# A two-layer decoder on eight cores: the maxima of the first attention pairs ahead of the scan, one pair per early step, and work moved between ScalarE, VectorE and GpSimd

## The chip, the cores and the metric

The kernel runs on one Trainium2 chip, the same program on all 8 cores. Every core computes the whole first layer for itself and splits only the last stages, so the cores do not wait for one another inside the stretch that this document is about. The time is the device time of the slowest core in microseconds (us). The engines are TensorE (PE), VectorE (DVE), ScalarE (ACT), GpSimd (POOL) and SyncE (SP), whose queue issues all transfers here. TensorE's clock has two levels, 1.2 and 2.4 GHz; the profile gives the granted clock as a share of the higher one.

## What is computed

Two decoder layers on x of 4 batches x 256 tokens x 256. The stretch in question is the first layer, where two independent pieces of work run interleaved: a causal self-attention with ternary weights, and a selective state-space scan. In short:

```
x = x + attn(layernorm(x))        # 16 heads of 16, causal softmax, B = 4, S = 256
    q, k, v = bitlinear(...)      # ternary weights, 8-bit activations
x = x + mamba(ctx, layernorm(x))  # d_inner 256, d_state 16
    u  = silu(conv(ctx))
    dt = softplus(dt_proj(x_proj(u)) + b)
    h[n,t] = exp(-dt[t]*exp(A_log[n])) * h[n,t-1] + dt[t]*u[t]*B[n,t]
    y[t]   = D*u[t] + sum_n C[n,t]*h[n,t]
x = x + ffn(layernorm(x))         # ternary, quantised relu^2
# second layer: attention, cross-attention with the context, mixture of experts
```

## The kernel before

All engines' programs are written out by hand in one function, with named semaphores (`ev("...")`); the order in the text is the order on the engine. Everything between about 60 and 240 us is one loop of 32 steps, `for m in range(2 * NS)`, which every engine has. A step m is one state n = m // 2 on one half of the tokens (two batches, 2 x 128 channels x 512 tokens, as 128 x 1024).

**The scan in a step.** POOL's `scan_inputs(m)` multiplies DTU (dt times u) with a row of B into `DBU` (in the rows `scan_mem`). ACT's `decay(m)` writes exp(-dt A) into the PSUM banks `decays`, of which there is one copy, so that decay(m + 1) waits for scan(m). DVE's `scan(m)` (L1103) runs the recurrence into `ST` (in the rows `DA`), DVE's `read_out(m)` (L1111) multiplies by the C row, which PE spreads with `c_rows(m)` into bank 5, into `PROD`; POOL's `sum_states(m)` (L540) adds PROD to `Y`. Y starts as D*u, which POOL writes at L551.

**The attention in a step.** There are 32 pairs of heads (8 pairs x 4 batches), in groups of 4 (`GP`). Pair s is in the step that the table `PAIRS_AT` gives it, mostly m = s + 2. First the maxima: PE's `scores(n)` writes scores of pair n into bank 1 (the "full" half, 128x512) and bank 0 (the "part" half, 128x256), DVE's `maxima(n)` reduces them (L1092, L1095) into `MX`. Since there is one set of banks, scores(n) waits for maxima(n - 1). The maxima run ahead: steps 0, 1 and 2 have two pairs each (0 and 1, 2 and 3, 4 and 5), later steps m have pair m + 3, to pair 31 in step 28. For a group of four, `max_parts` (ACT) and `max_rows` (PE) turn the maxima into three bf16 rows each (parts 0, 1 and 2 of `MR`), going back and forth; this "turnover" is in steps 5, 9, 13, 17, 21, 25 and 29, and for group 0 in step 2. Then PE's `scores_t(s)` computes the scores transposed, less the maxima, in banks 2 and 3; ACT's `exponentials(s)` write `PX` (in the rows `PRT`); PE's `values(s)` multiplies with V into bank 4; for every second pair ACT's `heads_out` (`OT`), PE's `heads_turned` and DVE's `attention_out(g)` (L1122, L1123) finish the heads. values(s) of an even s waits for attention_out(s // 2 - 1).

**Order in a step.** DVE: scan(m), read_out(m), maxima, attention_out. PE: c_rows(m), values(s - 1), scores, scores_t(s), with max_rows between. ACT: max_parts 0 and 1 at a turnover (or heads_out), decay(m + 1), max_parts 2, exponentials, and then a piece of rounding FFN weights (`ternary`, 16 pieces, from step 4 to step 24). POOL: sum_states(m), scan_inputs(m + 2). Step 29 has two pairs, 27 and 28, step 30 has 29 and 30, step 31 has 31.

**Before the loop** DVE forms dt (softplus, with the rounding error of 1 + exp(-|x|) taken back in): L1067 rounds 1 + T2 and takes 1 off, L1069 negates A, L1072 the error, L1076 and L1080 add error and logarithm, L1083 and L1084 multiply dt by u. At the same time ACT's `high_parts` and POOL's `low_parts` (L515) split queries and keys in two parts of fewer bits, SP writes the parts to DRAM (`split_out`, called by `parts_out`, six transfers a batch) and reads them back stacked (`stacks(v)`, two pairs each, five transfers). stacks(0) and (1) are issued after batches 0 and 1 have been written out. stacks(2) and (3) need zeroed buffers, which POOL's memsets (L560 to L563) make inside step 0 of its loop, after all parts have been written.

**After the loop** SP loads the cross-attention's weights `wkv` over the place of a stacks buffer, once scores_t(31) is done (`st_mm`), and PE's `context(0)` waits for them.

## Time and profile before

| | us |
|---|---|
| median of 3 runs (438.11 to 438.82) | 438.79 |
| the profiled execution: time | 439.57 |
| its span, core 2, the slowest | 437.9 |
| the cores' spans | 427.8 to 437.9 |
| busy on core 2: PE, DVE, ACT, POOL | 343.8, 307.0, 230.6, 220.2 |

The profiled execution's own time is 1.67 us above the span of its slowest core and 0.78 us above the median. All positions below are us from the start of core 2's span. In a row of the time-ordered view the columns are start, duration, engine, line, operation, output <- inputs, shapes, count, and in brackets the idle time of the engine just before and what ended it. A row with a count above 1 covers several instructions one after another.

### The profile page before, as it was taken

What the parts mean: (1) busy time and instruction counts of PE and PEld (TensorE: products, weight loads), DVE (VectorE), ACT (ScalarE), POOL (GpSimd) and SP (SyncE); (2) the same over time, 40 slices, a digit from 0 to 9 for tenths busy, and PEclk for the clock granted to TensorE, in tenths of its full rate; (3) what the DMA queues carried; (4) which work ended last, traced back from release to release, by engine and by line L of the source; (5) the groups of instructions that cost most, each with busy time, mean ns of one, the idle gap of its engine ahead of it and who ended that gap; (6) DMA issues with size and microseconds to landing.
All of it is one profiled execution on the core that took longest, in us unless ns stands there. A gap on an engine that the chain in (4) does not pass through costs nothing. (4 is left out here: it accounts for less than half of the span.)

```text
span 437.9 us, 5705 instructions; the slowest of 8 cores (427.8 to 437.9 us)
## 1 busy us (share of the span) xinstructions
PE 343.8 (79%) x1959; PEld 228.1 (52%) x1959; DVE 307.0 (70%) x562; ACT 230.6 (53%) x484; POOL 220.2 (50%) x170
## 2 busy tenths in 40 slices
PE   5998713797778878778675577889688998999997
PEld 2443312455445445445342234568467877896665
DVE  1989988589998989999936476799964213734322
ACT  2557912256665656575542167899544434662221
POOL 7560969959999898999943001057500000000000
PEclk9789955579997989899869596999998979899999
DMA  8903476323433434254004202200379322000000
GB/s 207 295 4 100 150 215 163 124 64 109 130 110 91 113 92 133 80 125 127 9 1 103 88 1 88 105 1 1 135 276 310 145 90 103 1 0 0 2 0 12
DMA packets 16270, 42.74 MB, mean 98 GB/s; under 512 B 2505, under 2 KB 7634, under 8 KB 14962
## 3 DMA queue, kind: packets, MB, share of 16 engines
q1 hardware_dynamic: 16242, 42.39, 31.6%
q8 instruction: 15, 0.25, 0.2%
q14 instruction: 13, 0.11, 0.1%
HBM read 37.99 MB, written 4.39 MB: 97 GB/s over the span
## 5 line engine op out<-in xcount | busy, mean ns | idle before, releaser
L540 POOL TENSOR_TENSOR Y<-Y,PROD 128x1024 f32<-128x1024 f32 x32 | 75.5, 2360 | 20.5 <-DVE PROD L1111 20.4
L1103 DVE TENSOR_TENSOR_SCAN DA<-decays,scan_mem 128x1024 f32<-128x1024 f32 x32 | 73.0, 2280 | 5.4 <-issue 3.0
L530 POOL TENSOR_TENSOR scan_mem<-DTU,QTC 128x1024 f32<-128x1024 f32 x32 | 75.6, 2364 | 1.2 <-DVE DTU L1084 1.2
L569 POOL TENSOR_TENSOR ny<-nv,halves_down 128x4 f32<-128x4 f32 (+1 forms) x8 | 7.2, 900 | 119.0 <-DVE nv L971 118.9
L685 ACT ACTIVATE decays<-UD,A 128x510 f32<-128x510 f32 x64 | 41.4, 678 | 35.8 <-DVE DA L1103 29.9
L1349 PE MATMUL bank<-PRT,ATTN 128*17 128x256 f32 (+1 forms) x256 | 28.4, 342 | 23.6 <-ACT PRT L707 13.3
L1349 PE MATMUL bank<-KST,QST 128*128 128x128 f32 (+1 forms) x128 | 30.8, 356 | 18.6 <-DVE MX L1095 12.8
L1111 DVE TENSOR_TENSOR PROD<-DA,bank 128x1024 f32<-128x1024 f32 x32 | 39.1, 1221 | 2.9
L1349 PEld LDWEIGHTS bank<-KST,QST 128*128 128x128 f32 x128 | 23.8, 231 | 26.8 <-DVE MX L1095 13.4
L1349 PEld LDWEIGHTS bank<-PRT,ATTN 128*17 128x17 f32 x256 | 12.0, 98 | 39.4 <-ACT PRT L707 33.6
L1349 PE MATMUL bank<-QST,KST 128*128 128x512 f32 x64 | 29.5, 461 | 0.0
L1092 DVE TENSOR_REDUCE MX<-bank 128x2 f32<-128x512 f32 x32 | 21.9, 685 | 7.5 <-PE bank L1349 7.5
L705 ACT ACTIVATE PRT<-bank 128x512 f32<-128x512 f32 x32 | 18.8, 588 | 11.1 <-PE bank L1349 10.6
L1349 PE MATMUL bank<-MR,SEL 128*128 128x128 bf16 (+1 forms) x128 | 22.7, 262 | 0.0
L697 ACT ACTIVATE MR<-bank 24x256 bf16<-24x256 f32 x24 | 9.0, 374 | 25.6 <-PE bank L1349 25.6
L1349 PE MATMUL bank<-BC,SEL 128*128 128x512 bf16 x32 | 13.3, 416 | 10.3 <-DVE PROD L1111 8.9
L1349 PE MATMUL bank<-causal,identb 128*128 128x256 bf16 x64 | 21.0, 328 | 0.0
L1349 PE MATMUL bank<-identf,MXR 128*24 128x128 f32 x96 | 18.8, 331 | 2.2 <-ACT MR L697 1.7
L1349 PE MATMUL bank<-identb,causal 128*128 128x256 bf16 x64 | 19.4, 302 | 0.0
L962 DVE BATCH_NORM_STATS2 stats<-X 128x6 f32<-128x256 f32 x32 | 11.1, 413 | 9.3 <-DMA X<-x_dram 9.1
L1349 PE MATMUL bank<-CFR,XN 128*128 128x512 f32 x64 | 16.4, 401 | 1.5 <-DVE XN L1178 1.5
L1338 DVE TENSOR_TENSOR PRT<-QTC,bank 128x384 f32<-128x384 f32 x8 | 4.4, 554 | 18.8 <-ACT QTC L925 18.8
(346 smaller groups left out, 866.2 us busy)
## 6 DMA issues: line engine op xcount, KB each, us to landing
QTC<-rows_b SPq DMA_DIRECT2D x16, 512.0 KB, 5.0
QST<-q_parts SPq DMA_DIRECT2D x64, 64.0 KB, 1.9
KST<-k_parts SPq DMA_DIRECT2D x16, 256.0 KB, 3.2
WEA<-we_dram SPq DMA_DIRECT2D x4, 768.0 KB, 8.9
QK<-wkv_dram SPq DMA_DIRECT2D x1, 2048.0 KB, 10.6
WQ<-wq_dram SPq DMA_DIRECT2D x1, 2048.0 KB, 8.2
UD<-wo_dram SPq DMA_DIRECT2D x1, 2048.0 KB, 8.9
X<-x_dram SPq DMA_DIRECT2D x1, 1024.0 KB, 7.4
```

The costliest lines, as they stand in the source:

```text
L530: pool.tensor_tensor(DBU[:, half].rearrange("p (k n) -> p k n", k=KD), DTU[:, :, cs], BROW[:, i % 2, cs].unsqueeze(1).broadcast_to([P, KD, ...
L540: pool.tensor_tensor(ys, ys, PROD[:, m % 2].rearrange("p (k b) l -> p k (b l)", k=KD), ALU.add).then_inc(ev("y_acc"), 1)
L569: pool.tensor_tensor(ny[:, t0:t0 + tiles], nv[:, t0:t0 + tiles], halves_down[:, 0:tiles], ALU.pow).then_inc(ev("root"), 1)
L685: ins = act.activation(DAP[:, 2 * k:2 * k + 2, 1:], DT[:, k, half * 512:half * 512 + 512].rearrange("p (b l) -> p b l", b=2)[:, :, 1:], AC ...
L697: act.activation(MR[PART:PART + 6 * GP, g % 2, :], bank[O_BANK][PART:PART + 6 * GP, 0:S], ACT.Copy).then_inc(ev("mr"), 1)
L705: act.activation(PX[:, s % 2, 0:2 * S], bank[KT0_BANK][:], ACT.Exp).then_inc(ev("exp0"), 1)
L962: ins = dve.bn_stats(stats[:, t, :], X[:, t, :])
L1092: dve.tensor_reduce(MX[:, g % 2, 1, 2 * u:2 * u + 2], bank[1][:].rearrange("p (j k) -> p j k", j=2), AX.X, ALU.max, negate=True)
L1103: dve.tensor_tensor_scan(ST.rearrange("p g l -> p (g l)"), decays[:], DBU[:, m % 2], 0.0, ALU.mult, ALU.add).then_inc(ev("scan"), 1)
L1111: dve.tensor_tensor(PROD[:, m % 2].rearrange("p (k b) l -> p k b l", k=KD), ST.rearrange("p (k b) l -> p k b l", k=KD), bank[C_BANK][:].re ...
L1338: own(dve.tensor_tensor(HE[:, g % 2, :], SG[:, g % 2, :], bank[3 + 2 * (g % 2)][:, 0:GW], ALU.mult))
L1349: return pe.matmul(o, l, r, start=start, stop=stop)
```

## The change

- `MAXIMA_AT` replaces the rule for the maxima: pairs 0 and 1 ahead of the loop, then 2, 3, 4 in steps 0, 1, 2, pairs 5 and 6 in step 3, pair 7 in step 4, m + 3 from step 5 on. Pair 1 has banks 3 and 2 of its own, and doesn't wait for pair 0.
- ACT's turnover: decay(m + 1) stands ahead of part 1, and the exponentials ahead of part 2. The ternary pieces are spread from step 4 to step 31, none in the step ahead of a turnover (but 4 and 8).
- scan_inputs(0) waits only for the first token half of DTU, which DVE now makes in three pieces.
- The start of Y (D*u) moves from POOL to ACT, behind decay(0). POOL's memsets for stacks 2 and 3 move ahead of its loop and wait for the queries' parts only; SP writes the queries of all batches ahead of the keys of batches 1 to 3, and stacks(0) follows the first batch's six transfers and the second's queries.
- The rounding of 1 + T2 and the negation of A move from DVE to ACT; DVE's subtraction takes the 1 off.
- attention_out(13) and (14) move behind scan(30) and scan(31).
- SEL (selector matrix) is written out by ACT and not by POOL; its four small sums go to the front of POOL's program.

```diff
+MAXIMA_AT = [[2], [3], [4], [5, 6], [7]] + [[m + LEAD - OFF] if m + LEAD - OFF < NPAIR else [] for m in range(5, 2 * NS)]
+SCORE_BANKS = ((1, 0), (KT1_BANK, KT0_BANK))
...
-            parts_out(0)
-            parts_out(1)
+            queries_out(0)
+            keys_out(0)
+            queries_out(1)
             sp.wait_ge(ev("parts0"), 16 * 6)
             sp.wait_ge(ev("zero"), 1)
             stacks(0)
             stacks(1)
-            parts_out(2)
-            parts_out(3)
+            queries_out(2)
+            queries_out(3)
+            for b in range(1, B):
+                keys_out(b)
             b_row(2)
-            sp.wait_ge(ev("parts0"), 16 * 12)
-            sp.wait_ge(ev("parts1"), 16 * 12)
             sp.wait_ge(ev("zero"), 2)
             sp.wait_ge(ev("dt_sum"), KD)
             stacks(2)
             stacks(3)
+            sp.wait_ge(ev("k_parts"), 16 * 12)
...
+            pool.wait_ge(ev("dt_first"), 1)
+            scan_inputs(0)
             pool.wait_ge(ev("dt_ready"), 2)
-            scan_inputs(0)
             scan_inputs(1)
-
-            for k in range(KD):
-                own(pool.tensor_scalar(Y[:, k, :], U[:, k, :], pch[:, k, TAPS + 1:TAPS + 2], 1.0, ALU.mult, ALU.mult))
+            pool.wait_ge(ev("dbu"), 2)
+            pool.wait_ge(ev("q_parts"), 16 * 6)
+            own(pool.memset(QSR[2][64:, 0].bitcast(F32), 0.0))
...
+            act.wait_ge(ev("sel"), 1)
+            act.activation(SEL[:], comb[:].unsqueeze(2).broadcast_to([P, 2 * NS, P]), ACT.Copy).then_inc(ev("sel"), 1)
             act.wait_ge(load["w0"], whole["w0"])
...
+            act.activation(A2[:], A2[:], ACT.Copy, scale=-1.0).then_inc(ev("a_exp"), 1)
...
             high_parts(0)
+            act.wait_ge(ev("dt_exp"), 1)
+            act.activation(T1, T2, ACT.Identity, bias=onesf[:, 0:1]).then_inc(ev("dt_round"), 1)
             high_parts(1)
...
             decay(0)
+            for k in range(KD):
+                ins = act.activation(Y[:, k, :], U[:, k, :], ACT.Copy, scale=pch[:, k, TAPS + 1:TAPS + 2])
+            ins.then_inc(ev("y_init"), 1)
...
                     if turnover:
                         max_parts(g, 0)
-                        max_parts(g, 1)
...
                     if turnover:
-                        max_parts(g, 2)
+                        max_parts(g, 1)
                     if s >= 0:
                         for kt in range(2):
                             exponentials(s, kt)
-                if m >= 4 and m % 4 != 1 and done < 16:
+                    if turnover:
+                        max_parts(g, 2)
+                if m >= 4 and (m % 4 > 1 or m in (4, 8)):
...
-            dve.tensor_scalar(T1, T2, 1.0, 1.0, ALU.add, ALU.subtract).then_inc(ev("dt_round"), 1)
-            dve.wait_ge(ev("a_exp"), 1)
-            dve.tensor_scalar(A2[:], A2[:], -1.0, None, ALU.mult).then_inc(ev("a_neg"), 1)
...
-                ins = dve.tensor_tensor(T1[:, k], T2[:, k], T1[:, k], ALU.subtract)
+                ins = dve.scalar_tensor_tensor(T1[:, k], T1[:, k], 1.0, T2[:, k], ALU.subtract, ALU.subtract)
...
+            for n in range(2):
+                maxima(n)
             for m in range(2 * NS):
                 scan(m)
+                if m >= 30:
+                    attention_out(m - 17)
                 read_out(m)
-                for n in (range(2 * m, 2 * m + 2) if m < 3 else (m + LEAD - OFF,)):
...
+                for n in MAXIMA_AT[m]:
+                    maxima(n)
+                if m <= 28:
...
-                if n:
+                if n > 1:
                     pe.wait_ge(ev("mx"), n)
```

How the order changes, at three places. First VectorE from the products DTU to the second scan. bank1 and bank0, bank3 and bank2 hold the scores of a pair, scan_mem the scan's inputs. Before:

```order
L1083 TENSOR_TENSOR DTU<-UD 128x512 [waits dt_sum]
L1084 TENSOR_TENSOR DTU<-UD 128x1024
L1103 SCALAR_TENSOR_TENSOR DA<-decays,scan_mem 128x1024 [waits cm,da,dbu]
L1111 TENSOR_TENSOR PROD<-DA,bank5 128x1024 [waits y_acc,scan,c_mm]
L1092 TENSOR_REDUCE MX<-bank1 128x2 [waits s_mm]
L1095 TENSOR_REDUCE MX<-bank0 128x2 [waits s_mm]
L1092 TENSOR_REDUCE MX<-bank1 128x2 [waits s_mm]
L1095 TENSOR_REDUCE MX<-bank0 128x2 [waits s_mm]
L1103 SCALAR_TENSOR_TENSOR DA<-decays,scan_mem 128x1024 [waits cm,da,dbu]
```

And after:

```order
L1094 TENSOR_TENSOR DTU<-UD 128x512 [waits dt_sum]
L1095 TENSOR_TENSOR DTU<-UD 128x512
L1097 TENSOR_TENSOR DTU<-UD 128x512
L1106 TENSOR_REDUCE MX<-bank1 128x2 [waits s_mm]
L1109 TENSOR_REDUCE MX<-bank0 128x2 [waits s_mm]
L1106 TENSOR_REDUCE MX<-bank3 128x2 [waits s_mm]
L1109 TENSOR_REDUCE MX<-bank2 128x2 [waits s_mm]
L1117 SCALAR_TENSOR_TENSOR DA<-decays,scan_mem 128x1024 [waits cm,da,dbu]
L1125 TENSOR_TENSOR PROD<-DA,bank5 128x1024 [waits y_acc,scan,c_mm]
L1106 TENSOR_REDUCE MX<-bank1 128x2 [waits s_mm]
L1109 TENSOR_REDUCE MX<-bank0 128x2 [waits s_mm]
L1117 SCALAR_TENSOR_TENSOR DA<-decays,scan_mem 128x1024 [waits cm,da,dbu]
```

Two pairs of maxima stand ahead of the first scan, and one pair follows it where there were two.

Second, ScalarE at a turnover, the one of step 9. MXR holds the group's maxima, MR their parts, decays the next step's factors (two instructions), PRT the exponentials. Before:

```order
L694 ACTIVATE MXR<-MX 128x48 [waits mx]
L697 ACTIVATE MR<-bank 24x256 [waits t_mm] x2
L685 ACTIVATE decays<-UD,A 128x2x255 [waits scan]
L685 ACTIVATE decays<-UD,A 128x2x255
L697 ACTIVATE MR<-bank 24x256 [waits t_mm]
L705 ACTIVATE PRT<-bank 128x512 [waits o_mm,st_mm]
L707 ACTIVATE PRT<-bank 128x256 [waits st_mm]
```

And after:

```order
L705 ACTIVATE MXR<-MX 128x48 [waits mx]
L708 ACTIVATE MR<-bank 24x256 [waits t_mm]
L696 ACTIVATE decays<-UD,A 128x2x255 [waits scan]
L696 ACTIVATE decays<-UD,A 128x2x255
L708 ACTIVATE MR<-bank 24x256 [waits t_mm]
L716 ACTIVATE PRT<-bank 128x512 [waits o_mm,st_mm]
L718 ACTIVATE PRT<-bank 128x256 [waits st_mm]
L708 ACTIVATE MR<-bank 24x256 [waits t_mm]
```

The decays are behind one MR row instead of two, and the last MR row is behind the exponentials.

Third, VectorE in the last steps. rden and XN are attention_out. Before, from step 29's scan on:

```order
L1103 SCALAR_TENSOR_TENSOR DA<-decays,scan_mem 128x1024 [waits cm,da,dbu]
L1111 TENSOR_TENSOR PROD<-DA,bank5 128x1024 [waits y_acc,scan,c_mm]
L1122 RECIPROCAL rden<-bank4 128x8 [waits o_t]
L1123 TENSOR_TENSOR XN<-bank4,rden 128x2x64 [waits own_v]
L1103 SCALAR_TENSOR_TENSOR DA<-decays,scan_mem 128x1024 [waits cm,da,dbu]
L1111 TENSOR_TENSOR PROD<-DA,bank5 128x1024 [waits y_acc,scan,c_mm]
```

And after, from step 30's scan on:

```order
L1117 SCALAR_TENSOR_TENSOR DA<-decays,scan_mem 128x1024 [waits cm,da,dbu]
L1136 RECIPROCAL rden<-bank4 128x8 [waits o_t]
L1137 TENSOR_TENSOR XN<-bank4,rden 128x2x64 [waits own_v]
L1125 TENSOR_TENSOR PROD<-DA,bank5 128x1024 [waits y_acc,scan,c_mm]
L1117 SCALAR_TENSOR_TENSOR DA<-decays,scan_mem 128x1024 [waits cm,da,dbu]
```

scan(30) no longer stands behind attention_out(13), and the same holds for scan(31) and attention_out(14).

## Rows read from the trace of the kernel before

**Rows 1.** The view of the cores, the slowest: span, mean granted clock of TensorE.
```profile
core 2: 437.9 us, clock 0.884
```

**Rows 2.** The chain that ended last, end of the loop (start, duration, what).
```profile
233.41 1.98 PE bank L1349 x16
235.41 10.59 DMA QK<-wkv_dram
```

**Rows 3.** Page, costliest groups: busy us, mean ns of one, idle before.
```profile
L540 POOL TENSOR_TENSOR Y<-Y,PROD 128x1024 f32<-128x1024 f32 x32 | 75.5, 2360 | 20.5 <-DVE PROD L1111 20.4
L1103 DVE TENSOR_TENSOR_SCAN DA<-decays,scan_mem 128x1024 f32<-128x1024 f32 x32 | 73.0, 2280 | 5.4 <-issue 3.0
```

**Rows 4.** Time-ordered view, VectorE, 46 to 67 us, up to the first scan.
```profile
46.61 2.11 DVE L1067 TENSOR_SCALAR DA<-PROD 128x2048 f32<-128x2048 f32 x1
...
49.81 3.42 DVE L1072 TENSOR_TENSOR DA<-PROD,DA 128x1024 f32<-128x1024 f32 x2
53.27 4.37 DVE L1076 TENSOR_TENSOR UD<-UD,DA 128x1024 f32<-128x1024 f32 x2
57.67 3.30 DVE L1080 TENSOR_TENSOR UD<-UD,Y 128x1024 f32<-128x1024 f32 x2
...
66.36 2.29 DVE L1103 TENSOR_TENSOR_SCAN DA<-decays,scan_mem 128x1024 f32<-128x1024 f32 x1 [2.45 <-POOL scan_mem L530]
```

**Rows 5.** Time-ordered view, GpSimd, 54 to 69 us.
```profile
54.32 4.44 POOL L515 TENSOR_TENSOR QK<-QK,PRT 128x512 fp32r<-128x512 f32 x2
...
63.98 4.63 POOL L530 TENSOR_TENSOR scan_mem<-DTU,QTC 128x1024 f32<-128x1024 f32 x2 [1.16 <-DVE DTU L1084]
```

**Rows 6.** Time-ordered view, SyncE's queue: the first transfer of stacks(0).
```profile
54.93 1.90 SPq L361 DMA_DIRECT2D QST<-q_parts  x4
```

**Rows 7.** Time-ordered view, VectorE, steps 0 to 6.
```profile
72.01 0.69 DVE L1092 TENSOR_REDUCE MX<-bank 128x2 f32<-128x512 f32 x1 [1.12 <-PE bank L1349]
...
79.53 2.28 DVE L1103 TENSOR_TENSOR_SCAN DA<-decays,scan_mem 128x1024 f32<-128x1024 f32 x1
...
85.76 0.69 DVE L1092 TENSOR_REDUCE MX<-bank 128x2 f32<-128x512 f32 x1 [2.64 <-PE bank L1349]
...
88.85 2.28 DVE L1103 TENSOR_TENSOR_SCAN DA<-decays,scan_mem 128x1024 f32<-128x1024 f32 x1
...
98.96 2.28 DVE L1103 TENSOR_TENSOR_SCAN DA<-decays,scan_mem 128x1024 f32<-128x1024 f32 x1
...
103.40 2.28 DVE L1103 TENSOR_TENSOR_SCAN DA<-decays,scan_mem 128x1024 f32<-128x1024 f32 x1
...
108.28 2.28 DVE L1103 TENSOR_TENSOR_SCAN DA<-decays,scan_mem 128x1024 f32<-128x1024 f32 x1
```

**Rows 8.** Time-ordered view, TensorE: c_rows(14), behind a turnover.
```profile
143.54 0.61 PE L1349 MATMUL bank<-BC,SEL 128*128 128x512 bf16 x1
```

**Rows 9.** Windows: busy us of PE, PEld, DVE, ACT, POOL, granted clock, DMA.
```profile
70.00:80.00 10.00, 5.61 (x20) 3.67 (x20) 7.66 (x11) 1.58 (x4) 9.69 (x8) 0.50 0.39 85
...
90.00:100.00 10.00, 8.49 (x64) 4.99 (x62) 9.08 (x11) 6.01 (x13) 6.93 (x3) 0.85 0.29 79
```

**Rows 10.** Time-ordered view, VectorE: after two turnovers, and in step 29.
```profile
142.04 2.29 DVE L1103 TENSOR_TENSOR_SCAN DA<-decays,scan_mem 128x1024 f32<-128x1024 f32 x1 [1.02 <-issue]
...
146.40 0.69 DVE L1092 TENSOR_REDUCE MX<-bank 128x2 f32<-128x512 f32 x1 [0.76 <-PE bank L1349]
...
214.99 2.28 DVE L1103 TENSOR_TENSOR_SCAN DA<-decays,scan_mem 128x1024 f32<-128x1024 f32 x1
...
225.20 0.21 DVE L1122 RECIPROCAL rden<-bank 128x8 f32<-128x8 f32 x1 [6.62 <-PE bank L1519]
```

**Rows 11.** Time-ordered view, ScalarE: exponential of dt, MR part 2 in step 13, decay(31).
```profile
41.26 1.91 ACT L655 ACTIVATE PROD<-DA 128x2048 f32<-128x2048 f32 x1
...
143.64 0.37 ACT L697 ACTIVATE MR<-bank 24x256 bf16<-24x256 f32 x1 [1.69 <-PE bank L1349]
...
227.96 1.30 ACT L685 ACTIVATE decays<-UD,A 128x510 f32<-128x510 f32 x2 [0.81 <-DVE DA L1103]
```

80 lines of the change are left out of this document (40 added, 40 removed).

## The prediction

> **What bounds the kernel now.** I read the cores first. Core 2 is the slowest [rows 1], and it is the profiled one, so its positions are used throughout. Then the chain that ended last, at the place where the loop of 32 steps ends: scores_t(31), in a run of PE work that ends at 235.4, releases the transfer of wkv, 10.59 us long, and nothing but that transfer stands between the loop and what follows [rows 2]. So the rest of the kernel begins when scores_t(31) is done, and whatever brings this forward by a us brings the end forward by a us, since all that follows (wkv, the projections, the second layer) hangs on it in the same way as before. The question is thus when scores_t(31) is done.
>
> Who sets the pace inside the loop is in VectorE's rows. From scan 5 on a step without attention_out takes 4.44 us (98.96 to 103.40) and one with it 4.88 (103.40 to 108.28) [rows 7]. In these rows DVE has no idle time in brackets, so it is the bound. Two steps make 9.32, and the 24 steps from scan 5 (98.96) to scan 29 (214.99) would take 12 x 9.32 = 111.84; they take 116.03 [rows 7, 10]. The 4.19 us between are waits at turnovers: 1.02 ahead of scan 14 and 0.76 in it [rows 10], the like in two later turnovers. GpSimd is next to the bound: two operations a step, some 2.36 us each with the few hundredths that they overlap [rows 3], so 4.66 to 4.72 a step against DVE's mean of 4.66.
>
> Before scan 5 the steps are longer. Scan 0 begins at 66.36, after 2.45 us of waiting for POOL's inputs [rows 4], scan 5 at 98.96: 32.6 us for five steps, where five of DVE's plain ones would be 22.6. At the other end, DVE waits 6.62 us for attention_out(13) and has scan 30 behind it in its queue [rows 10].
>
> **Until scan 0.** DVE's L1067 begins at 46.61. It and L1069 go to ACT. DVE's first remaining operation began at 49.81 [rows 4]. ACT's rounding of 128x2048 is costed by its exponential of the same shape, 1.91 us [rows 11]; it can begin when ACT has split the first half of queries and keys, about 45.3, so DVE goes on at 47.3, 2.5 us sooner. Not all of that is kept. L1072 to L1080 are six operations, which took 1.71 (3.42 for two) to 2.2 us each while POOL's low_parts ran, to 58.76 (54.32 + 4.44) [rows 4, 5], and 1.1 behind that (the last of L1080's 3.30 for two). Moving 2.5 us to the front puts 2.5 / 2.2 = 1.1 further operations beside POOL, and they cost 1.1 us each less at the end: 1.3 us sooner. Bounds: 0.4, if the new scalar_tensor_tensor blocks more than the tensor_tensor did, and 3.3, if the operation taken away gives POOL its 0.8 us back as well and nothing is lost. I take 1.3, because both of its prices are rows of the same kind of operation.
>
> Here a rule of the Trainium skill can be held against the rows, "SBUF — State Buffer", section "Who interferes with whom": VectorE with two SBUF inputs and a reading GpSimd instruction exclude each other for a whole instruction. The 2.2 us beside POOL against 1.1 alone agree. By the rule the new form, which also has two SBUF inputs, is no cheaper, and DVE and POOL alternate strictly; counted so, the gain would be 1.1 and not 1.3.
>
> Behind it, the inputs of scan 0 now need only DTU's first half. POOL's two scan inputs took 4.63 us [rows 5]; the first could begin about 0.9 sooner but runs beside DVE's last DTU piece, for a net 0.5. DVE however now has two pairs of maxima there, 2 x 1.05, and they fill the 2.45 us of waiting [rows 4] and the 0.5. So scan 0 is 1.3 sooner, at 65.06, with pairs 0 and 1 done. This wants their scores in time: SP had issued all twelve transfers of two batches before stacks(0) at 54.93 and did not wait for a landing there [rows 6]; four key transfers of batch 1 (2.7 us of issue) now come later. stacks(0) can go at 52.4 to 54.9, the scores at 57.6 to 60.1, and DVE asks for them at about 62.8. This is cover of 2.7 us or more; without it each us of lateness would be a us on scan 0.
>
> SEL on ACT (two such pieces as the 1.91 us one [rows 11], 3.8) lies in ACT's wait for the weights, which is 5.7 us long, and POOL's four small sums put off the first transposes by 0.9 with PE waiting anyway for the context: nothing. Y's start on ACT (2.2 us) lies behind decay(0), while ACT waits for scan 0: nothing. It frees POOL, whose memsets take its place.
>
> **Steps 0 to 4.** With two pairs a step took 6.59: the second pair waits 1.12 for PE [rows 7] since the banks are one set. Now steps 0 and 1 have one pair, 4.44 each. Step 2 holds max_rows of the first group, and its maxima begin 6.23 after its scan (79.53 to 85.76 [rows 7]); 2.64 of this is the wait, for a chain of ACT and PE that starts at the scan's end and is unchanged. One pair then takes 0.93 (4.44 less the 3.51 at which maxima begin when nothing waits), so step 2 is 7.16. Scan 3: 65.06 + 8.88 + 7.16 = 81.1, against 88.85: 7.7 sooner. Step 3 gives back: it has pairs 5 and 6. 3.51, a wait for scores(5) behind values(0) on PE of about 1.1, 0.93, 1.12 for the second pair, 0.93: 7.6. Step 4 is a plain 4.88. Scan 5 at 93.6 against 98.96: 5.4 sooner. Stacks 2 and 3 have to keep up: their zeroes come at about 69.2 and no longer from within step 0, SP is through with all keys at 68.7, the data are there at 74.5 and scores(4) asks at 79.1. ACT's first MXR waits for all keys, landed by about 72, and is due at 74.
>
> **Steps 5 to 28.** decay(m + 1) ahead of part 1 takes away the waits of a turnover of the kind of the 1.02. What is late next is PE's c_rows, at half clock: c_rows(14) ended at 144.15 [rows 8], and DVE would want it at 143.4, so 0.75 of that turnover stays. The 0.76 in step 14 came from values(11), behind exponentials that stood behind MR's part 2 at 143.64 [rows 11]; these now come first, and it goes. At the other two slow turnovers c_rows was in time (163.3 and 183.2). Kept of 4.19: about 1.0. Gain 3.2, with 1.5 and 4.2 as bounds. POOL must hold 4.66 for this; it does so in before where nothing waits, with 0.7 us in hand.
>
> **The tail.** scan 30 leaves the queue behind attention_out(13) and can run at once, 6 us sooner than 225.65; decay(31), at 227.96 [rows 11], no longer holds up the exponentials of pair 29. The chain that stays is the attention's own: turnover 7, then pairs 27 to 31, each through ACT and PE. In it the part-2 row moves behind the exponentials (0.8 sooner for values(27)), and the 1.30 of decay(31) leaves the way of pair 29 but partly returns behind pair 28. Together 1.35, bounds 0.5 and 2.5. The last two ternary pieces (0.7 each) lie in ACT's waits.
>
> **Sum.** 5.4 + 3.2 + 1.35 = 9.95, say 9.9. From 439.57 this gives 429.7, and from the median, 0.78 lower, **428.9 us**.
>
> **Rivals.** (a) *The clock holds the gain down.* PE's clock was half (0.50) from 70 to 80, with 5.61 us of PE work in ten, and rose only after the dense stretch that began at 84.7, within 90 to 100 (0.85) [rows 9]. With one pair a step PE is emptier in steps 0 to 2 and the dense part is shorter. If the clock rises only in step 5, values(1) and the second heads are late: 1.2 us at scan 5. And if turnovers stay as PE-bound as after step 13, only 1.5 is kept there and 0.5 in the tail: 5.4 - 1.2 + 1.5 + 0.5 = 6.2, less 1 for more contention before scan 0, so 5.2: 433.6. The Trainium skill, "TensorE: Matmul & The Clock Gate", section "What's actually happening", has an idle array fall to 1.2 GHz and return to 2.4 GHz only once it is kept busy. By that rule a stretch thinned out costs clock, which speaks for this rival; the 0.50 with 5.61 us busy agrees. Against it: the same dense run (scores(4), scores_t(0), values(0), scores(5)) is still there. (b) *More is gained*: 3.3 before scan 0 instead of 1.3 and all 4.2 of the waits: 7.4 + 4.2 + 1.35 = 12.95, 425.8; with 2.5 in the tail 424.7. Core 0's waits at turnovers are longer than core 2's, so it would not become the slowest. (c) *The start is won and lost again to POOL*: at 4.72 a step over 24 steps POOL takes 113.3 [rows 3], 0.5 above the 112.8 that DVE is left with, and the gain is 9.4: 429.4, which is inside the forecast's own range. (d) *Slower.* A step's PE work is about 4.7 us at mixed clock but about 6.5 at half: values 1.48, scores 1.6, scores_t 2.1, c_rows 0.6, a transposition 0.7. If the new spacing leaves PE at half clock through ordinary steps, each costs 6.5 - 4.66 = 1.85, and from the sixth of the 24 on (9.9 / 1.85 = 5.4) the kernel is slower; with eight it is 438.79 - 9.9 + 14.8 = 443.7. Against it: steps between turnovers keep their work and their density.
>
> **How the numbers follow.** Forecast 0.62, own range 426.6 to 431.3 (rival c is in it). (a) 0.20. (b) 0.12. (d) 0.03. No change within 0.2%, with all gains hidden by something unseen, 0.03. Range 425.4 to 433.8: it takes in (b) but for its far end, and (a) by half, which leaves out some 0.2. A difference under 0.2% of this kernel can't be told from none. Faster 0.94, same 0.03, slower 0.03.
>
> **What would show it.** Of the profiled core: scan 0 some 1.3 us sooner and behind two pairs of maxima, with no idle time ahead of it for POOL; 4.44 from scan 0 to 1 and to 2; about 7.2 for step 2 with a wait near 2.6; about 7.6 for step 3; scan 5 near 93.6; from scan 5 to 29 about 113; scan 30 right behind read_out(29). Wrong would be: idle time ahead of maxima(0) (stacks late), ahead of scan 2 (POOL), half clock in steps 6 to 8, or a wkv transfer that begins later than 226.

## The result and the profile after

The changed kernel takes **425.62 us** (median of 4 runs, 424.71 to 426.57) beside 438.81 for the kernel before on the same chip: a ratio of 0.9691, 95% interval 0.9648 to 0.9734, so 13.2 us less (11.7 to 15.4). Forecast were 9.9 us and 428.9, with 425.4 as the low end. 0.9691 of the 438.79 that stands ahead of the prediction is 425.2, just below that end. The profiled execution took 425.07 us. On some of the chips used for the experiments, part of the cores took some 16 us longer in most executions of every kernel, that before included, so the experiments compare the mean span of the other cores. The view of the cores, for core 2 [rows 1] and for the slowest:

```profile
core 2: 423.0 us, clock 0.912
core 7: 423.4 us, clock 0.908
```

Core 2 lost 14.9 us of its span. Its VectorE rows say where (time-ordered view, 60 to 93 us; first column the start):

```profile
63.91 2.29 DVE L1117 TENSOR_TENSOR_SCAN DA<-decays,scan_mem 128x1024 f32<-128x1024 f32 x1 [0.38 <-POOL scan_mem L537]
...
68.36 2.28 DVE L1117 TENSOR_TENSOR_SCAN DA<-decays,scan_mem 128x1024 f32<-128x1024 f32 x1
...
73.27 2.29 DVE L1117 TENSOR_TENSOR_SCAN DA<-decays,scan_mem 128x1024 f32<-128x1024 f32 x1 [0.39 <-POOL scan_mem L537]
75.66 1.22 DVE L1125 TENSOR_TENSOR PROD<-DA,bank 128x1024 f32<-128x1024 f32 x1
80.44 0.69 DVE L1106 TENSOR_REDUCE MX<-bank 128x2 f32<-128x512 f32 x1 [3.56 <-PE bank L1367]
...
81.38 2.28 DVE L1117 TENSOR_TENSOR_SCAN DA<-decays,scan_mem 128x1024 f32<-128x1024 f32 x1
...
88.05 2.28 DVE L1117 TENSOR_TENSOR_SCAN DA<-decays,scan_mem 128x1024 f32<-128x1024 f32 x1
...
92.93 2.28 DVE L1117 TENSOR_TENSOR_SCAN DA<-decays,scan_mem 128x1024 f32<-128x1024 f32 x1
```

Scan 0 stands at 63.91 (66.36 before [rows 4]), with two pairs of maxima done ahead of it and 0.38 us of waiting where 2.45 were. Scan 5 stands at 92.93 (98.96 [rows 7]). Steps 0 to 4 last 4.45, 4.91, 8.11, 6.67 and 4.88 us. The same view from 204 us on (214.99, 225.20 and 225.65 before [rows 10]), and the chain at the end of the loop [rows 2]:

```profile
204.75 2.28 DVE L1117 TENSOR_TENSOR_SCAN DA<-decays,scan_mem 128x1024 f32<-128x1024 f32 x1
...
208.47 2.29 DVE L1117 TENSOR_TENSOR_SCAN DA<-decays,scan_mem 128x1024 f32<-128x1024 f32 x1
211.89 0.21 DVE L1136 RECIPROCAL rden<-bank 128x8 f32<-128x8 f32 x1 [1.12 <-PE bank L1538]
```

```profile
219.28 1.99 PE bank L1367 x16
221.26 0.02 issue
221.28 10.20 DMA QK<-wkv_dram
```

From scan 5 to scan 29 it is 111.82 us: on this core the 4.19 us of waits at turnovers are gone altogether. Scan 30 follows read_out(29) at once. And the transfer of wkv begins 16.53 us behind scan 29, where it began 20.42 behind it. Below, this last distance is called the **tail**. Behind the transfer's start nothing has changed much (202.5 us before, 201.7 after on core 2).

All terms, for core 2 and as the mean over the eight cores of the two profiled executions:

| term | forecast | core 2 | mean of 8 cores |
|---|---|---|---|
| until scan 0 | 1.3 | 2.45 | 2.12 |
| scan 0 to 5 | 4.1 | 3.58 | 3.80 |
| waits, scan 5 to 29 | 3.2 | 4.21 | 3.72 |
| tail | 1.35 | 3.89 | 2.81 |
| sum | 9.9 | 14.1 | 12.45 |

So in the mean two terms are right to within about 0.5 us, and the forecast fell short at the tail and ahead of scan 0. What stands out at the tail is TensorE's clock. Two windows of core 2, before and after (us, then busy us of PE, PEld, DVE, ACT, POOL, granted clock, DMA share, GB/s):

```profile
215.00:225.00 10.00, 7.41 (x41) 4.05 (x41) 3.49 (x3) 3.56 (x8) 8.30 (x4) 0.54 0.00 1
```

```profile
205.00:215.00 10.00, 7.22 (x62) 4.52 (x64) 7.65 (x7) 5.66 (x12) 8.74 (x5) 1.00 0.01 2
```

Turnover 7 lies in both. On core 2 it ran mostly at 1.2 GHz before (0.54 in the window) and at 2.4 GHz after (1.00). The same pieces of it in TensorE's time-ordered view, first of before, then of after:

```profile
216.63 1.05 PE L1349 MATMUL bank<-identf,MXR 128*24 128x128 f32 x4 [0.52 <-ACT MR L697]
...
219.88 1.05 PE L1349 MATMUL bank<-identf,MXR 128*24 128x128 f32 x4
...
222.50 1.48 PE L1349 MATMUL bank<-PRT,ATTN 128*17 128x256 f32 x8 [1.36 <-ACT PRT L707]
```

```profile
206.34 0.62 PE L1367 MATMUL bank<-identf,MXR 128*24 128x128 f32 x4 [0.53 <-ACT MR L708]
...
208.71 0.62 PE L1367 MATMUL bank<-identf,MXR 128*24 128x128 f32 x4 [0.51 <-ACT MR L708]
...
210.09 0.84 PE L1367 MATMUL bank<-PRT,ATTN 128*17 128x256 f32 x8 [0.66 <-ACT MR L708]
```

From the first of these rows to values(27) it is 5.87 us before and 3.75 after, and the matmuls themselves take 1.05 against 0.62 and 1.48 against 0.84. The new order is in that distance too, since values(27) no longer stands behind exponentials that wait for part 2. Two theories follow. **O**: the new order made the tail short and was priced too low. **K**: the order is worth what was forecast, and the rest is the clock.

### The profile page after: what moved, and what is told of

It is laid out like the page before. It is cut to its first block, busy times and chain, and to the rows that moved or that the text cites. A ratio compares the mean times of both kernels' runs of the same rounds, so it can differ in the third digit from the quotient of the medians.

```text
span 423.4 us, 5707 instructions; the slowest of 8 cores (419.4 to 423.4 us)
## 1 busy us (share of the span) xinstructions
PE 338.8 (80%) x1959; PEld 225.1 (53%) x1959; DVE 301.7 (71%) x561; ACT 239.9 (57%) x489; POOL 214.8 (51%) x167
## 4 chain that ended last, share of the span: by engine, by line
PE 30%; DVE 10%; ACT 8%; DMA 2%; issue 2%; POOL 1%; ACTq 0%; DVEq 0%
PE bank L1367 22%; PE decays L1367 4%; DMA QK<-wkv_dram 2%; DVE rm L1221 2%; ACT sqj L790 2%; PE decays L1731 1%; DVE UD L1226 1%; ACT ATTN L784 1%; ACT PROD L805 1%; PE bank L1690 1%; PE bank L1821 1%; ACT XN L818 1%; ACT QK L854 1%; PE decays L1892 1%; DVE XN L1196 1%
## 5 line engine op out<-in xcount | busy, mean ns | idle before, releaser
L547 POOL TENSOR_TENSOR Y<-Y,PROD 128x1024 f32<-128x1024 f32 x32 | 75.5, 2358 | 11.5 <-DVE PROD L1125 11.4
L537 POOL TENSOR_TENSOR scan_mem<-DTU,QTC 128x1024 f32<-128x1024 f32 x32 | 76.1, 2379 | 0.6 <-DVE DTU L1095 0.6
L1367 PE MATMUL bank<-KST,QST 128*128 128x128 f32 (+1 forms) x128 | 29.9, 350 | 11.9 <-DMA KST<-k_parts 8.7
L1367 PE MATMUL bank<-QST,KST 128*128 128x512 f32 x64 | 28.6, 447 | 0.0
L716 ACT ACTIVATE PRT<-bank 128x512 f32<-128x512 f32 x32 | 18.8, 587 | 12.4 <-PE bank L1367 12.1
L1367 PE MATMUL bank<-BC,SEL 128*128 128x512 bf16 x32 | 13.5, 423 | 12.1 <-DVE PROD L1125 12.1
L1367 PE MATMUL bank<-identb 128*128 128x512 bf16 x55 | 16.5, 452 | 2.3 <-POOL identb L462 2.3
```

The source lines that it names most:

```text
L537: pool.tensor_tensor(DBU[:, half].rearrange("p (k n) -> p k n", k=KD), DTU[:, :, cs], BROW[:, i % 2, cs].unsqueeze(1).broadcast_to([P, KD, ...
L547: pool.tensor_tensor(ys, ys, PROD[:, m % 2].rearrange("p (k b) l -> p k (b l)", k=KD), ALU.add).then_inc(ev("y_acc"), 1)
L716: act.activation(PX[:, s % 2, 0:2 * S], bank[KT0_BANK][:], ACT.Exp).then_inc(ev("exp0"), 1)
L1367: return pe.matmul(o, l, r, start=start, stop=stop)
```

## Experiments

The runs fell on five chips, in groups of two to four kernels. The column "us against before" is the mean span of the cores without the 16 us, over all executions, less that of the kernel before on the same chip (433.1 to 434.7, for after the profiled execution of before; uncertain by about 0.5 us, for x8_ctx and x9_start8 1.0). The other columns are stretches of the profiled execution. Up to the transfer of wkv nothing of the 16 us is in them, and they are means over eight cores. "Clock behind scan 29" is the granted clock of the 10 us from scan 29 on. For the two kernels of this case:

| kernel | us against before | scan 0 | scan 0 to 5 | waits 5 to 29 | clock behind scan 29 | tail |
|---|---|---|---|---|---|---|
| before | 0 | 64.96 | 32.20 | 4.31 | 0.64 | 20.12 |
| after | -12.1 | 62.84 | 28.40 | 0.59 | 0.86 | 17.31 |

**The two reorders alone, in the kernel before (b3_tail_both):**

```diff
@@ ACT, loop: at a turnover
                         max_parts(g, 0)
-                        max_parts(g, 1)
...
                     if turnover:
-                        max_parts(g, 2)
+                        max_parts(g, 1)
                     if s >= 0:
                         for kt in range(2):
                             exponentials(s, kt)
+                    if turnover:
+                        max_parts(g, 2)
@@ DVE, loop
                 scan(m)
+                if m >= 30:
+                    attention_out(m - 17)
...
+                if m <= 28:
                     for s in PAIRS_AT[m]:
```

> The kernel before with two edits of the change alone, both at turnovers and at the end of the loop: decay(m + 1) and the exponentials between the parts of the maxima, and attention_out(13) and (14) put behind scan 30 and scan 31. Nothing is changed ahead of step 5. The forecast priced these two at 3.2 + 1.35 = 4.6 us. Theory O (order: the two reorders bring what the trace of after shows behind step 5, 4.2 + 4.3 us on core 2, at whatever clock): 7.5 to 8.5 us below before, scan 29 to scores_t(31)'s end 16.5 us (20.4 in before). Theory K (clock: more than the forecast came only because TensorE ran at full clock in turnover 7, and this comes from the changed early steps): 4.0 to 5.0 us below before, with the granted clock behind scan 29 still near 0.55 on most cores and 19 us or more from scan 29 to scores_t(31)'s end.

**The clock alone (b4_fill29):**

```diff
                 c_rows(m)
+                if m == 29:
+                    pe.wait_ge(ev("mx"), NPAIR)
+                    keep_clock(4, 1)
```

> The kernel before with four matmuls more of 128x512 bf16 in TensorE's idle time behind c_rows(29) (written to a bank that nothing reads any more), some 0.9 us of work at full clock in a gap of 1.1 us. It keeps the array busy just before turnover 7, whose clock was 0.50 on core 2. Theory K (the clock of turnover 7 is what made the tail long): granted clock above 0.8 in the 10 us behind scan 29 on most cores, 2 to 3 us below before. Theory O (only the order matters): within 0.5 us of before. If the four matmuls only come late and hold no clock: 0 to 1 us above before.

**Either reorder undone in the changed kernel:** ScalarE's order at turnovers (a1_turn), and attention_out(13) and (14) (a2_tail). The diffs are the two pieces of b3_tail_both, reversed.

> The changed kernel with ScalarE's order at turnovers as before: parts 0 and 1 of the maxima, then decay(m + 1), then part 2, then the exponentials. Both theories expect the waits at turnovers back (4.2 us over 24 steps were there on core 2 of before, 0.0 are left in after). Theory O: 4.2 for these and about 1.5 in the tail, 5 to 6 us above after. Theory K: if the waits come from a clock that is low at turnovers and the clock is higher now, 1 to 3 us above after.

> The changed kernel with attention_out(13) and (14) back in steps 29 and 30, in front of scan 30 and scan 31. The forecast gave this edit and the order at turnover 7 together 1.35 us. Theory O: scan 30 waits again for attention_out(13) and decay(31) lies again behind it, in front of pair 29's or 30's exponentials: 1.3 to 2.5 us above after. Theory K: 0.5 us above after or less, while the granted clock behind scan 29 stays near that of after (0.83 to 1.0).

| kernel | us against before | scan 0 to 5 | waits 5 to 29 | clock behind scan 29 | tail |
|---|---|---|---|---|---|
| b3_tail_both | -5.7 | 32.20 | 0.60 | 0.73 | 18.04 |
| b4_fill29 | -2.0 | 32.26 | 5.09 | 0.96 | 18.07 |
| a1_turn | -5.3 | 28.61 | 3.41 | 0.59 | 20.33 |
| a2_tail | -9.0 | 28.49 | 0.56 | 0.85 | 18.04 |

The four matmuls in the idle time of step 29 leave the order as it was, and the tail is 2.05 us shorter, which theory O can't explain. TensorE's rows of b4_fill29, core 3:

```profile
212.06 1.04 PE L1349 MATMUL bank<-identb 128*128 128x512 bf16 x4 [0.54 <-DVE MX L1095]
...
214.41 0.62 PE L1349 MATMUL bank<-identf,MXR 128*24 128x128 f32 x4 [0.54 <-ACT MR L697]
```

Sorted by each core's granted clock behind scan 29, the tails form a table in which both effects can be read (cores with a clock between these levels are left out):

| order of | clock 1.00 | 0.83 | 0.66 | 0.52 to 0.56 |
|---|---|---|---|---|
| before, b4_fill29, b5_sel, b6_round, b7_selround | 17.2 to 17.9 | | 19.8 to 20.1 | 20.1 to 21.3 |
| a1_turn | | | | 20.1 to 21.3 |
| a2_tail | 17.35 | 18.0 to 18.1 | 19.24 | |
| after, b3_tail_both | 16.5 | 17.3 to 17.4 | 18.4 | 19.5 to 19.6 |

Down a column the order is worth 0.7 to 1.4 us at full clock and 0.5 to 1.8 at half. Along a row the clock is worth 3.0. So the second half of theory K stands: the order brought about what was forecast (1.35), and the further 1.5 to 2.5 came with the clock. Where the clock came from, theory K had wrong. For b3_tail_both it expected a clock still near 0.55, since the changed early steps were to have raised it, and 4.0 to 5.0 us below before. The clock rose to 0.73 without them, and the run lies 5.7 below, between both theories. With the old early steps in the changed kernel it is 0.76 (a6_maxima, below). What goes with it is ScalarE's order: the mean clock behind scan 29 is 0.54 to 0.64 in the five kernels with ScalarE's old order and no filling (before, a1_turn, b5_sel, b6_round, b7_selround), and 0.73 to 0.90 in the nine with the new order and no filling there. Why is not shown: core 2's rows just ahead of turnover 7 have the same idle times, 0.8 and 1.07 us, before and after.

a2_tail lies 1.9 to 3.1 us above the changed kernel (-12.1 and, below, -10.9), but only 0.4 to 0.7 of this is the tail. Its scan 0 came at 64.07, 1.2 us later than in after, on a chip where six of its cores had a clock of 0.81 there.

The waits from scan 5 to 29 go with ScalarE's order, 4.3 to 0.6 in b3_tail_both and back to 3.4 in a1_turn, which lies 5.6 to 6.8 us above the changed kernel (2.8 of it these waits, 3.0 the tail). But the clock is a condition of them. For each of the six turnovers from step 5 to 25, take the granted clock from its scan to 1 us behind the next scan, and the waits of the four steps from there. In before these waits are 0.3 us or less wherever that clock was 1.00, 0.8 to 1.6 where it was 0.72 to 0.75, and 1.9 to 2.1 where it was 0.56 to 0.58. Core 6 had 1.00 at all six and lost 0.29 us in all. In after they are nothing at 1.00 and at 0.69, and 1.2 at 0.57 to 0.59. So the old order cost next to nothing at full clock, and the new one bears a lower clock better. What is left is of the kind that the forecast named, c_rows late behind a turnover at half clock (after, core 1, VectorE, in step 14):

```profile
136.57 1.22 DVE L1125 TENSOR_TENSOR PROD<-DA,bank 128x1024 f32<-128x1024 f32 x1 [1.05 <-PE bank L1367]
```

**Ahead of scan 0: SEL back on GpSimd (a3_sel), the rounding back on VectorE (a7_round),** beside the changed kernel as it is (a4_after). The diff of a3_sel:

```diff
@@ POOL
+            pool.tensor_scalar(SEL[:], comb[:].unsqueeze(2)..., 1.0, 1.0, ALU.mult, ALU.mult
+                               ).then_inc(ev("sel"), 1)
@@ ACT
-            act.activation(SEL[:], comb[:].unsqueeze(2)..., ACT.Copy).then_inc(ev("sel"), 1)
```

and of a7_round:

```diff
@@ ACT
-            act.activation(T1, T2, ACT.Identity, bias=onesf[:, 0:1]).then_inc(ev("dt_round"), 1)
@@ DVE
+            dve.tensor_scalar(T1, T2, 1.0, 1.0, ALU.add, ALU.subtract).then_inc(ev("dt_round"), 1)
```

In a3_sel the four small sums go back too, and in a7_round the negation of A and the two subtractions.

> The changed kernel as it is, as the baseline of this chip for the edits beside it. Expected, from its own trace and from the edits of it on another chip: scan 0 between 62 and 64 on average over the cores, 28.3 us from scan 0 to scan 5, at most 1.2 us of waits from scan 5 to 29, and from scan 29 to scores_t(31)'s end 16.5 us where the granted clock behind scan 29 is 1.0, 17.3 where it is 0.83, 19.5 where it is near 0.54. Some 12 us below before on cores whose clock is not disturbed.

> The changed kernel with SEL's 3.6 us copy back on GpSimd, and the four small sums back behind the convolution's weights. The forecast priced this part at nothing, since it lies in ScalarE's wait for the weights. Theory N (nothing): scan 0 within 0.3 us of the changed kernel's on average over the cores. Theory S (what came more than forecast ahead of scan 0, 2.1 us on average against 1.3, was the copy: VectorE's first operation on it took 3.60 us in before, as long as the copy beside it on GpSimd, and 0.17 in after): scan 0 is 0.8 to 1.6 us later. From scan 0 on both expect the same as in the changed kernel.

> The changed kernel with the rounding of exp(dt) and the sign of A back on VectorE, and the tensor_tensor subtraction in place of the scalar_tensor_tensor. The forecast priced this at 1.3 us ahead of scan 0, bounds 0.4 and 3.3. With SEL's copy priced at nothing the whole forecast gain ahead of scan 0 was this. If it is right: scan 0 is 1.3 us later on average over the cores than in the changed kernel (62.7 over four profiled executions of it), so near 64.0. If the gain came from SEL's copy instead (1.5 us measured when it goes back): 63.2 or less.

And each alone, and both, in the kernel before (the same pieces, with + and - exchanged):

> The kernel before with SEL's copy on ScalarE and the four small sums ahead of the convolution's weights, nothing else of the change. VectorE's first DTU product began at 59.5 us on average over the cores in three profiled executions of kernels whose start is that of before, and at 57.5 to 58.5 where SEL and the rounding are both moved. Theory A (the two add up, 0.5 here and 1.5 there, as the forecast's separate terms would have it): 59.0. Theory M (each gain is kept only if the other is there, since a chain of VectorE and one of GpSimd and TensorE end close together ahead of scan 0): 59.3 to 59.5, nothing. Theory S (SEL's 3.6 us alone bring the most): 58.0 to 58.4.

> The kernel before with the rounding of exp(dt) and the sign of A on ScalarE, nothing else of the change. Forecast: 1.3 us ahead of scan 0, so the first DTU product at 58.2 on average. Theory A: 58.1 to 58.3. Theory M: 59.0, since only 0.5 was kept in the changed kernel without SEL's move. In either case scan 0 follows the product at the distance of before, 5.4 us, and the rest is unchanged.

> The kernel before with both moves to ScalarE, nothing else of the change. If nothing else in the change touches the stretch up to the first DTU product: 57.5 to 58.0, as in the changed kernel. If the new order of the key transfers on SyncE has a part in it (fewer transfers beside VectorE's and GpSimd's work there): 58.3 or later. Time 1 to 2 us below before.

| kernel | us against before | scan 0 | first DTU product | tail, clock |
|---|---|---|---|---|
| a4_after | -10.9 | 62.90 | 57.69 | 17.69, 0.79 |
| a3_sel | -10.9 | 64.23 | 59.02 | 17.59, 0.81 |
| a7_round | -12.0 | 64.80 | 59.60 | 17.12, 0.90 |
| b5_sel | -0.2 | 65.90 | 60.55 | 20.83, 0.54 |
| b6_round | -0.6 | 63.98 | 58.62 | 19.51, 0.64 |
| b7_selround | -1.3 | 65.28 | 59.93 | 20.31, 0.57 |

Taken as means, as the expectations take them, these contradict each other: SEL's move costs 1.0 in one place and gains 1.3 in another. The cores tell more. On some cores TensorE ran at a granted clock of 0.81 through this whole stretch (a4_after, core 2, 20 to 30 us), on others at 1.00 (core 5):

```profile
20.00:30.00 10.00, 10.00 (x32) 4.59 (x31) 8.21 (x26) 6.32 (x9) 6.68 (x13) 0.81 0.05 16
```

```profile
20.00:30.00 10.00, 9.93 (x40) 4.82 (x39) 9.65 (x29) 7.22 (x9) 6.68 (x13) 1.00 0.08 25
```

TensorE has no idle time left on the first kind. From the start of the convolution to the first DTU product the first kind takes 48.9 to 49.2 us, with SEL's copy on either engine. The second kind takes 45.2 to 46.1 with it on ScalarE (five cores of a4_after; the sixth, with a late context, 47.5) and 47.2 to 47.6 with it on GpSimd (four cores of a3_sel). There VectorE stands while GpSimd copies; VectorE's row and GpSimd's in a3_sel, core 2:

```profile
12.87 3.81 DVE L962 TENSOR_SCALAR ni<-nv 128x8 int32<-128x8 int32 x1
```

```profile
12.80 3.60 POOL L497 TENSOR_SCALAR SEL<-comb 128x4096 bf16<-128x4096 f32 x1
```

The kernel before had the same (a tensor_tensor of 128x8 took 3.60 us beside it). The other instructions of that size take 0.17. The Trainium skill ("SBUF — State Buffer", section "Who interferes with whom") has whoever comes second blocked for the whole instruction, not slowed. By that rule VectorE loses all of the 3.6 us, and the row of 3.81 us agrees. So the term of zero for SEL was wrong where TensorE is at full clock, by 1.8 us. Alone in the kernel before it brought nothing; no core of b5_sel had full clock throughout, so that run doesn't speak against this. The rounding was forecast at 1.3. The means give 0.6 (b7_selround against b5_sel), 0.9 (b6_round against the 59.5 of the kernels with the start of before) and 1.5 (58.05 in a6_maxima, whose start is that of the changed kernel, against a7_round on the same chip), because they mix kinds of cores. On cores of like clock and like length of the convolution's first 16 matmuls, the stretch from the start of the convolution to the first DTU product is 48.47 against 49.35 us (b7_selround core 3, b5_sel core 7), 48.29 against 49.23 and 49.35 (b6_round core 6, b4_fill29 cores 0 and 1) and 46.9 against 47.8 to 48.0 (a6_maxima and a7_round, cores 0 to 2). So it is worth some 0.9 us. The span of a3_sel's cores over all executions is that of a4_after, 422.2, so over a mix of cores SEL's move is worth less than 0.7 us of the end.

A second scatter lies ahead of this, in the convolution's first 16 matmuls: TensorE's row of before and of after, core 2, and of a4_after, core 7.

```profile
10.87 9.02 PE L1349 MATMUL bank<-CTXP,DA 128*128 128x512 f32 x16 [1.86 <-DMA CTXP<-ctxT_dram]
```

```profile
11.18 7.14 PE L1367 MATMUL bank<-CTXP,DA 128*128 128x512 f32 x16 [1.52 <-DMA CTXP<-ctxT_dram]
```

```profile
13.45 9.89 PE L1367 MATMUL bank<-CTXP,DA 128*128 128x512 f32 x16 [3.17 <-DMA CTXP<-ctxT_dram]
```

Over the cores they took 8.25 us in the profiled execution of before and 7.19 in that of after, a difference of 1.06. In the other executions with either start the mean lies between 7.3 and 8.1. Not all of this reaches scan 0. From the start of the convolution to the first DTU product before took 48.4 us on cores 0 and 1 (16 matmuls in 7.3 and 7.1 us) and 50.1 on cores 2 and 3 (9.0), but 48.5 to 48.6 on cores 4 to 7, both for the 7.1 us of core 4 and for the 8.8 of the others. After took 47.5 on cores 0 to 3 and 45.9 to 46.3 on cores 4 to 7. So some 0.5 of the 2.12 us is the length of these matmuls in two executions and not the change. The other 1.6 is 0.9 on every core, as much as the rounding, and some 1.4 more on cores 4 to 7, whose clock from 20 to 30 us was 0.87 to 0.91 where the others had 0.81. That fits SEL's copy; the 1.4 is an estimate, since no run undoes SEL's move beside these two executions.

Whether idle time makes the matmuls long was tried with x3_fill_late (below) and more matmuls here:

```diff
-            keep_clock(3, 3)
+            keep_clock(8, 3)
             pe.wait_ge(load["ctxT"], whole["ctxT"])
```

> x3_fill_late (the changed kernel with four matmuls ahead of turnover 7 and 30 during the transfer of wkv) with eight in place of three matmuls of 128x512 bf16 in front of the convolution, so that TensorE is busy to about 10.5 us and not to 9.4. In twelve profiled executions with three, the convolution's first 16 matmuls took 7.14 us mostly where they began before 11.2 and 8.8 to 9.4 us where they began later. Theory I (idle time ahead of the convolution costs the clock): 7.2 us on every core that is not at a reduced clock throughout, mean below 7.4 (7.2 to 8.1 so far), and the slowest cores 1 to 2 us sooner at scan 0. Rival (the length is the chip's, not the idle time's): as before, 7.2 to 9.4 on the cores of one execution. Costs nothing where the context lands behind 10.5.

> As x9_start8 with twelve: busy to about 11.4 us. Theory I: 7.1 us on every core not at a reduced clock, but the convolution begins no sooner than 11.4, where it began at 10.9 on average, so 0.3 to 0.5 us later on average than with eight and no gain on the slowest core. Rival: as before in length and 0.5 us later.

x9_start8, TensorE, core 7, the 16 matmuls behind a context that landed late:

```profile
12.21 7.30 PE L1367 MATMUL bank<-CTXP,DA 128*128 128x512 f32 x16
```

They took 7.03 to 7.31 us on all cores in x9_start8 and 7.03 to 7.34 in x10_start12, where the kernels with three matmuls had some core above 7.7 in all executions but two. That speaks for idle time. No kernel with three was profiled on this chip, so the rival is not quite out. It gained nothing, since on this chip the clock from 20 to 30 us was 0.81 on every core and the start came later (11.5 and 12.1 on average, against 10.9): -12.1 and -11.3 us against before.

**The early steps: the old schedule of maxima in the changed kernel (a6_maxima):**

```diff
-MAXIMA_AT = [[2], [3], [4], [5, 6], [7]] + ...
+MAXIMA_AT = [[0, 1], [2, 3], [4, 5]] + ...
-SCORE_BANKS = ((1, 0), (KT1_BANK, KT0_BANK))
+SCORE_BANKS = ((1, 0), (1, 0))
@@ DVE and PE, ahead of the loop
-            for n in range(2):
-                maxima(n)
...
-            for n in range(2):
-                scores(n)
```

> The changed kernel with the schedule of maxima as before: two pairs in each of steps 0 to 2, none ahead of the loop, one set of score banks. The forecast put 4.1 us on the new schedule (32.6 us from scan 0 to 5 in before, 28.5 forecast, 28.3 to 29.0 in after). Expected if that term was priced by the right mechanism: 32 to 32.6 us from scan 0 to scan 5; ahead of scan 0 the 2.1 us of maxima are gone, but the wait for GpSimd's inputs that they filled stays, so scan 0 is at most 0.5 us sooner; 3.5 to 4.2 us above the changed kernel in all, and the waits from scan 5 to 29 as in after. Rival (the early steps are free once turnovers are mended, since TensorE catches up later): under 2 us above.

Measured: 32.12 us from scan 0 to 5, and -7.6 us against before, 3.3 to 4.5 above the changed kernel (431.73 us, where a7_round took 427.57 on that chip). The wait for GpSimd's inputs is back at 2.24 us (VectorE, core 2):

```profile
62.30 2.29 DVE L1117 TENSOR_TENSOR_SCAN DA<-decays,scan_mem 128x1024 f32<-128x1024 f32 x1 [2.24 <-POOL scan_mem L537]
```

The term of the early steps and its mechanism are confirmed, 3.7 us by this pair.

**Step 2.** It lasts 8.11 us on core 2, and not 7.16. TensorE's rows there, behind the last part of max_rows:

```profile
77.25 1.05 PE L1367 MATMUL bank<-identf,MXR 128*24 128x128 f32 x4 [1.18 <-ACT MR L708]
78.09 0.42 PE L1367 MATMUL bank<-MR,LESS 128*24 128x256 bf16 x1
79.36 0.80 PE L1367 MATMUL bank<-KST,QST 128*128 128x256 f32 x2 [0.85 <-DMA KST<-k_parts]
```

Everything is at half clock, and scores(4) waits for the transfers of stacks(2). Their issue was in time, their landing was not. On core 2 SyncE was through with the keys at 68.80, as forecast (68.7), but the last transfer of stacks(2), issued at 71.47, landed 7.9 us later, where the same line takes 3.0 us in the median (SyncE, then the view of line L367):

```profile
67.05 1.75 SPq L339 DMA_DIRECT2D k_parts<-QK  x2
...
71.47 0.57 SPq L367 DMA_DIRECT2D KST<-k_parts  x1
```

```profile
DMA to landing us min/median/max: 2.8/3.0/7.9
```

Where it had landed by 5.1 us behind scan 2 (cores 0 and 4 of after), step 2 lasted 7.18 us, just the forecast; on the other cores it landed 5.3 to 6.5 us behind scan 2, and the step lasted 7.3 to 8.6.

Three versions tried the clock and the transfer: x2_fill_early has keep_clock(5, 2) ahead of c_rows(1) and c_rows(2) and (2, 1, 3, 2) matmuls around the three max_rows; x6_keys starts from x3_fill_late with

```diff
@@ SP
-            for b in range(1, B):
+            for b in range(1, B - 1):
                 keys_out(b)
@@ ACT, behind Y's start: the four transfers of keys_out(3)
+                    act.dma_start(parts[1][B - 1, ...], tile[:, k, ...]).then_inc(ev("k_parts"), 16)
@@ PE
                         for j in range(3):
                             max_rows(0, j)
+                            if j == 1:
+                                scores(4)
```

and x7_keys_fill has both.

> The changed kernel with 18 matmuls more of 128x512 bf16, written to a bank that is free there: five ahead of c_rows(1), five ahead of c_rows(2), and eight around the three parts of max_rows in step 2, where TensorE waits for ScalarE and its granted clock is 0.50. Theory H (the clock's part of step 2: the forecast's wait of 2.6 us was 3.5 because everything on TensorE there runs at half clock and the array is idle before): granted clock from 70 to 80 above 0.8, scan 2 to scan 3 at 7.2 us or less (7.2 to 8.7 in after), 1 to 2 us below the changed kernel at scan 5. Rival (the wait is for the transfer of stacks(2), 0.85 us on core 2, and the added matmuls come in the way): scan 2 to scan 3 as before or up to 1 us more.

> A version meant to beat both: the changed kernel, the 34 late matmuls of x3_fill_late (which made it 424.15 us), and for step 2, whose next bound is the transfer of stacks(2): the four key transfers of batch 3 go out from ScalarE's queue, in its 4 us of idle time ahead of decay(1), and not from SyncE, where they stand 2.9 us long in front of stacks(2); and scores(4) stands between parts 1 and 2 of max_rows. Expected if the transfer and the order bind step 2: scan 2 to scan 3 at 5.7 to 6.5 us (7.2 to 9.1 in after), so 1 to 2 us below x3_fill_late, about 422.5. Rival (the chain of maxima through ScalarE at half clock binds, and scores(4) only pushes part 2 back, which holds up c_rows(3)): step 2 shorter, but scan 5 no sooner, 424. If ScalarE's issue of the transfers delays decay(1): scan 1 later by up to 1 us.

> x6_keys with 15 matmuls more of 128x512 bf16 in TensorE's idle time in steps 1 and 2 (five ahead of c_rows(1) and c_rows(2) each, five around the first parts of max_rows). By themselves they raised the granted clock from 70 to 80 us to 0.71 to 1.00, and on the cores where stacks(2) had landed the step from scan 2 to 3 fell to 6.6 us. Expected if the clock still counts once the transfer is out of the way: scan 2 to scan 3 at 5.5 to 6 us on every core, scan 5 another 0.5 to 1 us sooner, 421 to 422 us. Rival (they stand in front of work that is ready): no gain against x6_keys.

| kernel | us against before | clock 70 to 80 | scan 2 to 3 | scan 3 to 5 |
|---|---|---|---|---|
| a4_after | -10.9 | 0.50 to 0.62 | 7.50 | 11.19 |
| x2_fill_early | -11.8 | 0.71 to 1.00 | 7.49 | 11.49 |
| x6_keys | -12.2 | 0.50 | 7.05 | 13.90 |
| x7_keys_fill | -11.8 | 0.61 to 1.00 | 8.01 | 14.16 |

The clock rose in x2_fill_early and the step stayed: TensorE then waits for the same transfer, longer (core 7):

```profile
81.60 0.56 PE L1367 MATMUL bank<-KST,QST 128*128 128x256 f32 x2 [1.52 <-DMA KST<-k_parts]
```

Theory H holds only where the transfer is in time: on cores 0, 4 and 5 of x2_fill_early the step took 6.6 us, where a4_after had 7.17 at best. On the other cores it brought nothing, so the step's mean stayed, and the two steps behind it took 0.3 us more. The 0.9 us by which the run lies below a4_after are not explained by this stretch. A second queue doesn't help (x6_keys, core 5, SyncE, then ScalarE):

```profile
62.74 2.45 SPq L339 DMA_DIRECT2D k_parts<-PRT  x2
65.23 3.45 SPq L339 DMA_DIRECT2D k_parts<-QK  x2
```

```profile
76.29 0.24 ACT L705 ACTIVATE MXR<-MX 128x48 f32<-128x48 f32 x1 [2.24 <-DMA k_parts<-QK]
...
84.06 0.38 ACT L708 ACTIVATE MR<-bank 24x256 bf16<-24x256 f32 x1 [3.94 <-PE bank L1372]
```

SyncE's own issues of the same size took 1.92 and 1.38 us in the changed kernel (core 2) and take 2.45 and 3.45 beside ScalarE's (over all cores, these four took 2.8 to 3.2 us in after and 5.1 to 6.5 here), the keys land later than ScalarE wants them, and scores(4), moved ahead of part 2, holds part 2 back by 3.94 us. Scan 5 comes 2.8 us later than in a4_after, counted from scan 0, and the time is 427.02 us and not 422.5 (x7_keys_fill 427.83). The rival named in the expectation of x6_keys came true, and more: scan 5 is later, not just no sooner. What step 2 gains in x6_keys, 0.4 us in the mean, steps 3 and 4 lose with 2.7. The new queue and the new place of scores(4) were not tried apart, so their shares are not shown. The Trainium skill ("DMA: Bandwidth & Descriptors", section "Issuing engines are not separate DMA queues") has the transfers of all issuing engines share the same 16 DMA engines. That nothing landed sooner agrees: stacks(2) landed 3.2 to 7.1 us behind scan 2 here and 3.2 to 6.4 in a4_after.

**A version that beats both (x3_fill_late)** and a part of it (x8_ctx):

```diff
                 c_rows(m)
+                if m == 29:
+                    pe.wait_ge(ev("mx"), NPAIR)
+                    keep_clock(4, 1)
...
+            pe.wait_ge(ev("exp0"), 2 * NPAIR)
+            keep_clock(30, 2)
             pe.wait_ge(load["wkv"], whole["wkv"])
             context(0)
```

> The changed kernel with TensorE kept busy at two late places: four matmuls more of 128x512 bf16 behind c_rows(29), in front of turnover 7, and 30 in the 7 to 8 us in which it waits for the transfer of wkv. Theory K (turnover 7 is priced by the granted clock): clock behind scan 29 at 0.9 or more on every core and 16.5 to 17.3 us from scan 29 to scores_t(31)'s end, where a core of after with 0.54 took 19.5; that is 0 to 3 us on a core, and 0.5 to 1 us on the slowest. Behind wkv: context(0)'s four matmuls took 3.8 us at half clock against 1.88 at full, and five matmuls behind them 2.1 against 1.05, so 1.9 to 3.0 us less from the end of the transfer to the end. Rival: the four matmuls come in the way of turnover 7 on the cores whose clock was 1.0 already, 0.5 to 0.9 us, and the 30 run into the end of the transfer.

> The changed kernel with the 30 matmuls of 128x512 bf16 in TensorE's wait for the transfer of wkv alone, without the four ahead of turnover 7. From the issue of wkv to the end of the span the changed kernel took 200.2 to 201.7 us and x3_fill_late 198.6 to 199.0. Expected: 198.6 to 199.0 again, so 2 to 3 us below the changed kernel; from scan 29 to scores_t(31)'s end as in the changed kernel, 16.5 to 19.6 depending on the core's clock, where x3_fill_late had 16.5 on all eight.

x3_fill_late took **424.15 us** (ratio to before 0.9656, interval 0.9606 to 0.9706), beside 0.9734 (0.9696 to 0.9771) for a4_after on that chip. Over the cores it is 14.2 us below before, 3.3 below a4_after. The tail is 16.52 us at clock 1.00 on all eight cores. Behind the transfer of wkv, TensorE's row for context(0), in after and in x3_fill_late, core 7:

```profile
231.47 3.78 PE L1367 MATMUL decays<-QK,CTXP 128*128 128x512 f32 x4 [7.29 <-DMA QK<-wkv_dram]
```

```profile
219.32 6.64 PE L1367 MATMUL bank<-identb 128*128 128x512 bf16 x30
225.79 1.88 PE L1367 MATMUL decays<-QK,CTXP 128*128 128x512 f32 x4
```

From the issue of wkv to the end of the span it is 198.8 us in the median of the cores, against 200.2 in a4_after and 201.1 in after; in x8_ctx 198.0 to 199.9 on the six cores without the 16 us, 198.5 in the median. So the 30 matmuls bring 1.4 to 2.3 us, and the four some 1.2 (17.69 to 16.52). Another 1.0 of the 3.3 lies ahead of scan 0 (61.85 against 62.90), where the two kernels are the same. In all x8_ctx lies 14.4 us below before, as low as x3_fill_late, but by twelve core spans alone, which are too few to set the two apart.

## Why the prediction was right and wrong

- **Bound and place**: right. VectorE sets the steps, the loop's end is scores_t(31), and what follows it moved along.
- **Until scan 0**: 1.3 forecast, 2.12 in the mean. Some 0.5 of that is the length of the convolution's first matmuls in two single executions. The rounding, forecast at 1.3, is worth some 0.9. "SEL on ACT ... nothing" was wrong: VectorE stood 3.60 us beside that copy before, which is worth 1.8 us on cores whose TensorE is at full clock, nothing at 0.81, and by estimate 0.7 in this mean. The error was to ask only who waits for SEL and for ScalarE, and not what GpSimd's copy did to VectorE.
- **Steps 0 to 4**: 4.1 forecast, 3.6 on core 2 and 3.8 in the mean, by the mechanism given (a6_maxima). Inside, step 2 missed its "unchanged" wait of 2.64, which was 3.56: stacks(2) wasn't landed at 74.5 but at 79.3. SyncE's queue was free of keys when the forecast had it free; the transfers behind the keys then took over twice their usual time. Where they landed in time the step took its 7.18. Step 3 gave 0.9 back (6.67 for 7.6), and step 1 took 0.4 of waiting for GpSimd.
- **Steps 5 to 28**: 3.2 forecast, 3.7 in the mean and 4.2 on core 2, by ScalarE's order (b3_tail_both). The waits it removes occur only at turnovers below full clock. The left-over of 1.0, a c_rows late at half clock, is there in kind: 1.1 to 1.2 us on the four cores of after that had one such turnover, none on the others. That core 2 was among the others is luck.
- **The tail**: the step that failed. 1.35 forecast with 2.5 as the far bound; 2.8 in the mean, 3.9 on core 2. The order's part was sized well (0.7 to 1.4 us at full clock, 0.5 to 1.8 at half). The missing term is the clock of turnover 7, which the sum held at the half clock it had on core 2: 3.0 us between the two levels, seen again when four idle matmuls alone take 2.05 off before.
- **Rivals**: (a) expected the clock to fall with a thinner TensorE. From 70 to 80 us it is 0.50, as it was, and filling it left the mean of step 2 where it was (7.49 for 7.50); at turnover 7 it went up. (b), more gained, is nearest to what happened, but with its gain in the wrong place (3.3 ahead of scan 0). (c) and (d) have nothing for them: GpSimd's groups kept their means (2358 and 2379 ns).
- **Range**: its low end left no room for a tail above 2.5 together with the 4.2 of the waits, although core 4's tail in the profile of before, 17.5 us at clock 1.00, was there to be read beside core 2's 20.4.

## What to carry over

Before pricing an order of work by the slowest core's rows, look at the same stretch on the other cores: where their granted clock differs, the profile has the price of the clock in it, and both levels belong into the sum and the range. When an operation leaves GpSimd, look for a short VectorE instruction that lasts as long as it, since that time comes free as well. And where TensorE waits some microseconds for a transfer ahead of work on the critical path, idle matmuls into a free bank are the cheapest thing to try, but only where TensorE itself is late next; in step 2 they brought 0.6 us on the cores where the transfer had landed, and nothing on those where it had not.

## What the runs showed of the hardware

- The same tail took 16.5, 17.3, 18.4 or 19.5 us by the granted clock (1.00, 0.83, 0.66, 0.54) of otherwise equal cores. In a4_after, one execution of one program, the eight cores had clocks from 0.53 to 1.00 there. The Trainium skill's page "TensorE: Matmul & The Clock Gate", section "What's actually happening", has the slow stretch of one kernel vary from run to run. These rows show as much from core to core. With four matmuls more in the changed kernel, 40 cores of five kernels had 1.00; in b4_fill29, with the old order, five of eight had 1.00 and three 0.88 or 0.89.
- At a turnover the old order cost 0.3 us or less at clock 1.00 and 1.9 to 2.1 at 0.56 to 0.58, the new one nothing at 0.69 and 1.2 at 0.57 to 0.59.
- Behind idle time of up to 0.5 us, 1 of 43 cores took above 8.5 us for the convolution's first 16 matmuls, behind 0.5 to 1.5 us 10 of 51, behind 1.5 to 3.2 us 21 of 50, in the kernels with three matmuls ahead of it. All the others took 7.0 to 8.4.
- A 128x8 operation on VectorE took 3.60 or 3.81 us beside a 3.60 us copy on GpSimd, and 0.17 without it.
- Transfers that ScalarE issued beside SyncE's made SyncE's issues longer (four key transfers 2.8 to 3.2 us without them, 5.1 to 6.5 with them) and brought nothing forward.
- A transfer that landed 3.0 us behind its issue in the median took 7.9 when it was issued right behind twelve key transfers.
